# Batch 1's gate and hidden products as seven block products in place of eight, for two unit blocks and two token chunks at a time

## The diff under test

For batch 1 (chunks 2 and 3) two blocks of hidden units, two blocks of input channels and two chunks form a 2 by 2 by 2 product of blocks. Eight block products and their sums (24 matmuls of 512 columns) become seven block products of sums of blocks (21 matmuls), by the Winograd form of Strassen's scheme, once for the gate ("G") and once for the hidden product ("H") in each of four groups. The sums of weight blocks (4 for each of the two matrices) and of token blocks (4) are made on VectorE while batch 0's units run, each with its own high part (ScalarE; for the tokens VectorE) and low part (VectorE). Seven products land in four banks, and VectorE puts them together in five additions for each G or H; the low part of the hidden value moves from GpSimd to VectorE. Output matmuls ("O") keep their number and stand between G and H; the two chunks' outputs are accumulated at the same time, two 256-column blocks to a bank, and their residual additions stand together at the end.

```diff
-        ffn_units = [(c, ht) for c in range(NCH) for ht in range(HT)]
+        ffn_units = [(c, ht) for c in range(BCH) for ht in range(HT)]
         fin = ([("F", 0), ("at", 2), ("F", 1), ("F", 2), ("WO", 2, 0), ("WO", 2, 1), ("F", 3), ("SC", 2), ("last",),
-                ("at", 3), ("F", 4), ("F", 5), ("y_T", 2, 0), ("y_T", 2, 1), ("WO", 3, 0), ("WO", 3, 1), ("F", 6),
-                ("SC", 3), ("F", 7), ("y_T", 3, 0), ("y_T", 3, 1)]
-               + [("F", n) for n in range(8, len(ffn_units) + OUT_LAG)])
+                ("at", 3), ("sum", 0, 0), ("F", 4), ("sum", 0, 1), ("F", 5), ("y_T", 2, 0), ("y_T", 2, 1), ("WO", 3, 0),
+                ("WO", 3, 1), ("sum", 0, 2), ("F", 6), ("SC", 3), ("sum", 0, 3), ("F", 7), ("y_T", 3, 0), ("y_T", 3, 1)]
+               + [step for i in range(2 * SUMS) for step in [
+                   ("sum", 1, i) if i < SUMS else ("turn", i - SUMS), ("F", 8 + i)]]
+               + [("G", 0), ("F", 16), ("H", 0), ("F", 17)]
+               + [step for g in range(1, GROUPS) for step in [
+                   ("G", g), ("O", g - 1, 0, 2), ("H", g), ("O", g - 1, 2, 4)]] + [("O", GROUPS - 1, 0, 4)])
...
+        BLOCKS = ((0, 0), (1, 1), (1, 0), (0, 1))
+        BLOCK_BUF = (1, 2, 0, 3)
...
+            def copy_first(g, w):
+                i = 2 * g + w
+                act.wait_ge(product_filled, PRODUCTS * i + 1)
+                if i < 2:
+                    act.wait_ge(sum_lo_ready, 2 * SUMS)
+                else:
+                    act.wait_ge(added, ADDS * (i - 1))
+                nc.scalar.activation(partial[w][:, :], psum[:, A_BANK, :], ACT.Copy).then_inc(first_copied, 1)
+            def gate_silu(g, k):
+                i = 2 * g
+                if BLOCKS[k] == (0, 0):
+                    act.wait_ge(product_filled, PRODUCTS * i + 5)
+                    if g:
+                        act.wait_ge(h_made, block_no(g - 1, k))
+                    src = psum[:, A_BANK, :]
+                else:
+                    act.wait_ge(added, ADDS * i + (0, 3, 4, 5)[k])
+                    src = silu_g[k][:, :]
+                nc.scalar.activation(silu_g[k][:, :], src, ACT.Silu).then_inc(silu_done, 1)
+            def high_block(g, k):
+                act.wait_ge(h_made, block_no(g, k))
+                if g:
+                    act.wait_ge(block_used, block_no(g - 1, k))
+                elif k < 2:
+                    act.wait_ge(h_used, BCH * (HT - 1))
+                else:
+                    wait_filled(act, "out", BCH - 1, CT - 1)
+                nc.scalar.activation(h_hi[BLOCK_BUF[k]][:, :], h_f[k], ACT.Copy).then_inc(block_hi_ready, 1)
...
+                elif what == "G":
+                    g = rest[0]
+                    copy_first(g, 0)
+                    gate_silu(g, 0)
+                    gate_silu(g, 1)
+                    if g:
+                        high_block(g - 1, 2)
+                        high_block(g - 1, 3)
+                    gate_silu(g, 2)
+                    gate_silu(g, 3)
+                elif what == "H":
+                    g = rest[0]
+                    copy_first(g, 1)
+                    for k in range(2 if g < GROUPS - 1 else len(BLOCKS)):
+                        high_block(g, k)
...
+            def sum_weights(w, k):
+                s0, s1, s2, s3 = (space(i) for i in range(4))
+                if w == 0 and k == 0:
+                    dve.wait_ge(pv_done, NSTEP)
+                if k == 0:
+                    whole(s0, w, 1, 0)
+                    link(whole(s1, w, 1, 1))
+                    last = nc.vector.tensor_tensor(s1, s0, s1, ALU.add)
+                elif k == 1:
+                    link(whole(s2, w, 0, 0))
+                    last = nc.vector.tensor_tensor(s3, s1, s2, ALU.subtract)
+                elif k == 2:
+                    last = nc.vector.tensor_tensor(s0, s2, s0, ALU.subtract)
+                else:
+                    dve.wait_ge(sum_lo_ready, SUMS * w + 3)
+                    link(whole(s2, w, 0, 1))
+                    last = nc.vector.tensor_tensor(s2, s2, s3, ALU.subtract)
+                last.then_inc(sum_made, 1)
...
+            def sum_tokens(k):
+                b11, b12, b21, b22 = y_first[:, 0, :], yn_f[:, 0, :], y_first[:, 1, :], yn_f[:, 1, :]
+                if k == 0:
+                    for c in range(BCH, NCH):
+                        for kt in range(KT):
+                            wait_evacuated(dve, "y_T", c, kt)
+                    dve.wait_ge(yn_lo_ready, len(norm_no))
+                    wait_filled(dve, "WO", NCH - 1, 1)
+                    ins = nc.vector.tensor_tensor(b11, b12, b11, ALU.subtract)
+                elif k == 1:
+                    nc.vector.tensor_tensor(b12, b22, b12, ALU.subtract).then_inc(turn_made, 1)
+                    ins = nc.vector.tensor_tensor(b22, b22, b11, ALU.subtract)
+                elif k == 2:
+                    ins = None
+                else:
+                    ins = nc.vector.tensor_tensor(b21, b21, b22, ALU.subtract)
+                if ins is not None:
+                    ins.then_inc(turn_made, 1)
+                hi, lo = token_sum(k)
+                dve.wait_ge(turn_made, (1, 3, 3, 4)[k])
+                nc.vector.tensor_copy(hi, turn_space(k)).then_inc(turn_hi_ready, 1)
+                dve.wait_ge(turn_hi_ready, k + 1)
+                nc.vector.tensor_tensor(lo, turn_space(k), hi.bitcast(f32), ALU.subtract).then_inc(turn_lo_ready, 1)
...
+            def second(i):
+                dve.wait_ge(first_copied, i + 1)
+                dve.wait_ge(product_filled, PRODUCTS * i + 2)
+                nc.vector.tensor_tensor(partial[i % 2][:, :], psum[:, B_BANK, :], partial[i % 2][:, :], ALU.add
+                                        ).then_inc(added, 1)
+                dve.wait_ge(product_filled, PRODUCTS * i + 3)
+                dve.wait_ge(added, ADDS * i + 1)
+                nc.vector.tensor_tensor(third[:, :], psum[:, C_BANK, :], partial[i % 2][:, :], ALU.add).then_inc(added, 1)
+            def add_22(i, dst):
+                dve.wait_ge(product_filled, PRODUCTS * i + 4)
+                dve.wait_ge(added, ADDS * i + 2)
+                nc.vector.tensor_tensor(dst, psum[:, D_BANK, :], third[:, :], ALU.add).then_inc(added, 1)
+            def add_21(i, dst):
+                dve.wait_ge(product_filled, PRODUCTS * i + 6)
+                nc.vector.tensor_tensor(dst, psum[:, C_BANK, :], partial[i % 2][:, :], ALU.add).then_inc(added, 1)
+            def add_12(i, dst):
+                dve.wait_ge(product_filled, PRODUCTS * i + 7)
+                nc.vector.tensor_tensor(dst, psum[:, D_BANK, :], partial[i % 2][:, :], ALU.add).then_inc(added, 1)
+            def hidden(g, k, src):
+                dve.wait_ge(silu_done, block_no(g, k))
+                nc.vector.tensor_tensor(h_f[k], src, silu_g[k][:, :], ALU.mult).then_inc(h_made, 1)
+            def low_block(g, k):
+                dve.wait_ge(block_hi_ready, block_no(g, k))
+                nc.vector.tensor_tensor(h_lo[BLOCK_BUF[k]][:, :], h_f[k], h_hi[BLOCK_BUF[k]][:, :].bitcast(f32),
+                                        ALU.subtract).then_inc(block_lo_ready, 1)
+            def hidden_rest(g):
+                dve.wait_ge(added, ADDS * (2 * g + 2))
+                hidden(g, 2, h_f[2])
+                hidden(g, 3, h_f[3])
+            def gate_blocks(g):
+                i = 2 * g
+                second(i)
+                add_22(i, silu_g[1][:, :])
+                if g == 1:
+                    low_block(0, 0)
+                    low_block(0, 1)
+                if g:
+                    hidden_rest(g - 1)
+                if g:
+                    dve.wait_ge(h_made, block_no(g - 1, 2))
+                add_21(i, silu_g[2][:, :])
+                if g:
+                    dve.wait_ge(h_made, block_no(g - 1, 3))
+                add_12(i, silu_g[3][:, :])
+                if g:
+                    low_block(g - 1, 2)
+                    low_block(g - 1, 3)
+            def hidden_blocks(g):
+                i = 2 * g + 1
+                second(i)
+                if g == 0:
+                    dve.wait_ge(h_lo_ready, len(ffn_units))
+                add_22(i, h_f[1])
+                dve.wait_ge(product_filled, PRODUCTS * i + 5)
+                hidden(g, 0, psum[:, A_BANK, :])
+                dve.wait_ge(added, ADDS * i + 3)
+                hidden(g, 1, h_f[1])
+                add_21(i, h_f[2])
+                add_12(i, h_f[3])
+                if g:
+                    low_block(g, 0)
+                    low_block(g, 1)
+                if g == GROUPS - 1:
+                    hidden_rest(g)
+                    low_block(g, 2)
+                    low_block(g, 3)
...
+                if what == "O":
+                    if rest[0] == GROUPS - 1 and rest[1] == 0:
+                        for c in range(BCH, NCH):
+                            dve.wait_ge(x12_ready, c + 1)
+                            for tt in range(CT):
```

(169 more changed lines are left out.)

23 lines of the change are left out of this document (16 added, 7 removed).

## The program it belongs to

```python
def _swiglu(x, gate_w, hid_w, out_w):           # gate_w, hid_w: (1024, 256), out_w: (256, 1024)
    return jax.nn.silu(x @ gate_w.T) * (x @ hid_w.T) @ out_w.T
...
    x = x + _attention(_tc_rmsnorm(x, t, g1w, g1b, b1w, b1b), Wq, Wk, Wv, Wo)
    return x + _swiglu(_tc_rmsnorm(x, t, g2w, g2b, b2w, b2b), gate_w, hid_w, out_w)
```

## Where the time went without the edit

| what | value |
|---|---|
| time, median of 3 runs | 543.65 us (538.74 to 548.27) |
| profiled execution, own time | 539.16 us |
| its span in the trace | 537.4 us |
| TensorE busy (weight loads apart) | 525.8 us, 98% of the span |
| VectorE busy | 386.3 us, 72% |
| ScalarE busy | 367.8 us, 68% |
| GpSimd busy | 158.1 us, 29% |
| share of L1222 in the chain that ended last | 31% |
| granted TensorE clock in that execution | 1.0, so the 2.4 GHz level |

### Its profile

The page is one execution under the profiler, slowest core; times in us unless marked ns, Lnnn a source line. Parts: engine busy times, 40 slices in busy tenths (PEclk is TensorE's granted clock), DMA queues, the critical chain, the costliest instruction groups (busy, mean ns, idle before and its releaser), DMA issues.

```text
span 537.4 us, 10421 instructions
## 1 busy us (share of the span) xinstructions
PE 525.8 (98%) x4176; PEld 294.3 (55%) x4176; DVE 386.3 (72%) x430; ACT 367.8 (68%) x698; POOL 158.1 (29%) x163
## 2 busy tenths in 40 slices
PE   8899999999999999999999999999999999999997
PEld 7685653333333333344343333332268988888887
DVE  5737899999999999997979999995525431121212
ACT  3557458998998998987979988999964432232222
POOL 5128522122032220033310010102745742223322
PEclk9999999999999999999999999999999999999999
DMA  5478995012623513302400700000000010010101
GB/s 213 164 227 298 242 291 171 13 56 74 117 59 87 111 51 76 70 23 59 84 14 15 140 13 22 17 14 23 22 14 9 1 40 1 2 40 0 41 0 40
DMA packets 23446, 39.67 MB, mean 74 GB/s; under 512 B 7437, under 2 KB 10125, under 8 KB 23397
## 3 DMA queue, kind: packets, MB, share of 16 engines
q1 hardware_dynamic: 21140, 32.18, 21.9%
q10 hardware_dynamic: 2256, 6.82, 4.7%
HBM read 21.58 MB, written 15.07 MB: 68 GB/s over the span
## 4 chain that ended last, share of the span: by engine, by line
PE 89%; DVE 5%; ACT 3%; DMA 1%; issue 1%; ACTq 0%; POOL 0%; DVEq 0%
PE psum L1222 31%; PE psum L1240 29%; PE psum L1343 25%; DVE nmax L1056 2%; PE psum L1370 1%; ACT prob L918 1%; PE psum L1199 1%; DVE xs L1048 1%; PE psum L1323 1%; DMA scr_qk<-qk_parts 1%; DMA qc<-in_coef 1%; PE psum L1307 1%; PE psum L1279 1%; ACT qk_parts L835 0%; ACTq L529 0%
## 5 line engine op out<-in xcount | busy, mean ns | idle before, releaser
L1056 DVE TENSOR_REDUCE nmax<-psum 128x1 f32<-128x1024 f32 x256 | 309.2, 1221 | 21.7 <-PE psum L1240 21.7
L925 ACT ACTIVATE prob<-psum 128x512 f32<-128x512 f32 x456 | 246.2, 597 | 29.7 <-PE psum L1307 7.4
L1240 PE MATMUL psum<-k_st,q_st 48*128 48x512 f32 x512 | 176.9, 445 | 1.1 <-DVE nmax L1056 0.8
L1307 PE MATMUL psum<-q_st,k_st 50*128 50x512 f32 x456 | 166.5, 445 | 0.4 <-DMA q_st<-scr_max 0.4
L1343 PE MATMUL psum<-prob,v_sb 128*17 128x256 f32 (+1 forms) x1928 | 157.3, 398 | 1.2 <-ACT prob L918 0.4
L1240 PEld LDWEIGHTS psum<-k_st,q_st 48*128 48x128 f32 x512 | 73.3, 184 | 101.6 <-DVE nmax L1056 83.9
L1183 DVE TENSOR_TENSOR h_f<-psum,silu_g 128x512 f32<-128x512 f32 x32 | 22.1, 690 | 84.1 <-PE psum L1222 75.6
L1343 PEld LDWEIGHTS psum<-prob,v_sb 128*17 128x17 f32 x1928 | 32.0, 95 | 82.1 <-ACT prob L925 67.9
L973 ACT ACTIVATE silu_g<-psum 128x512 f32<-128x512 f32 x32 | 19.1, 596 | 75.0 <-PE psum L1222 75.0
L1307 PEld LDWEIGHTS psum<-q_st,k_st 50*128 50x128 f32 x456 | 69.1, 184 | 2.2 <-issue 0.8
L791 POOL TENSOR_TENSOR h_lo<-h_f,h_hi 128x512 fp32r<-128x512 f32 x32 | 41.3, 1292 | 76.4 <-ACT h_hi L948 76.4
(11 more groups left out here) (112 smaller groups left out, 559.8 us busy)
## 6 DMA issues: line engine op xcount, KB each, us to landing
scr_qk<-qk_parts SPq DMA_DIRECT2D x16, 512.0 KB, 3.9
k_st<-scr_qk SPq DMA_DIRECT2D x12, 384.0 KB, 6.4
q_st<-scr_qk SPq DMA_DIRECT2D x12, 384.0 KB, 8.9
scr_qk<-qk_parts SPq DMA_DIRECT2D x16, 256.0 KB, 5.1
f_raw<-in_ft ACTq DMA_DIRECT2D x6, 512.0 KB, 3.8
attn<-ot SPq DMA_DIRECT2D x64, 32.0 KB, 2.0
x_t<-in_xt SPq DMA_DIRECT2D x3, 512.0 KB, 3.2
out_x<-attn SPq DMA_DIRECT2D x3, 512.0 KB, 2.9
```

The costliest lines, as they stand in the source:

```text
L925: nc.scalar.activation(prob_of(s, *HEAD_ORDER[h]), e_bank("S", s, h), ACT.Exp).then_inc(e_used, 1)
L1056: nc.vector.tensor_reduce(out=nmax[:, b, e, pair, t:t + 1], in_=max_slot(item), axis=AX.XY, op=ALU.max, negate=True).then_inc(max_used, 1)
L1240: return nc.tensor.matmul(max_slot(item)[:, half, :], q_st[g % SLOTS][rows, pair, lt * P:(lt + 1) * P], k_st[g % SLOTS][rows, pair, half * ...
L1307: nc.tensor.matmul(e_bank("S", s, i), k_st[g % SLOTS][rows, pair, kt * P:(kt + 1) * P], q_st[g % SLOTS][rows, pair, half * HALF:(half + 1) ...
```

## Measured

Run time went up by 1.4%.

The changed kernel takes 548.9 us (median of 6 runs, 547.4 to 557.6) where the kernel before takes 543.3 (538.7 to 548.3): 1.0136 times, 95% interval 1.0088 to 1.0184. The ratio and its interval are taken over the executions in the fast state alone, so it is not the quotient of the two medians. The changed kernel is slower by 1.4%, which is clear of the noise and less than 2%. The forecast was 540.5.

A forecast was written before the change was run, and what follows sets the result against it. The prediction took TensorE as the limit in the feed-forward part. It summed -5.5 + 0.5 + 0.5 + 1.5 = -3 us, from 543.65 to about 540.5 us (0.6% faster), with 535 to 547 us as the range.

The forecast's parts named there:

- matmuls removed: Feed-forward products: 3 of 24 wide matmuls fewer in each of eight, 24 x 0.23 = 5.5 us saved on the last-ending chain.
- waits inside the products: Sixth and seventh block products wait for additions, with about half a microsecond of slack: few stalls, some 0.5 us in all.
- weight and token sums: About 35 VectorE operations, some 24 us, mostly in VectorE's idle time; may delay one last attention step: 0.5 us.
- end of the kernel: Last H's 13 VectorE operations against 2.9 us of cover, then two chunks' additions and stores together: about 1.5 us more.
- VectorE's 12.4 us against TensorE's 15.4: Work per group: 18 VectorE operations at 0.69 us against TensorE's 42 x 0.23 + 48 x 0.12; TensorE stays the limit.
- the rival that put 2.5 us of waiting into each of the four groups: VectorE's queue order limits each group, TensorE waiting 2.5 us in each of four: about 548 us; no separate chance given.
- My 0.69 us for each operation: Price per VectorE operation in a group's additions, multiplications and low parts: 18 operations at 0.69 us make 12.4 us.

## Afterwards

### Why the prediction was wrong

Forecast was 0.6% faster, as the sum -5.5 (matmuls removed) + 0.5 (waits inside the products) + 0.5 (weight and token sums) + 1.5 (end of the kernel). Measured was 1.4% slower. Three of the four terms were nearly right; the third was too small by a factor of 25 and carries the result. Below, units are counted from 0, and a turn is the time from the start of one unit's multiplication on VectorE to the start of the next one's.

- **24 wide matmuls less, -5.5 us; 0.5 us of waits inside the products.** Right, with about 0.2 us of waits. From the start of the last batch 0 unit's multiplication to the start of the last matmul it took 71.1 us before and 65.8 after, 5.3 us less. The chain of waits of the changed kernel runs through this part without leaving TensorE:

```profile
462.33 76.80 PE psum L1516 x450
...
539.22 1.40 DVE attn L1468 x4
540.61 0.04 issue
540.66 0.76 DVE attn L1468 x2
541.41 0.33 DVEq L74
541.74 0.33 DVE attn L1468
```

- **In each of the four groups of block products VectorE's 12.4 us against TensorE's 15.4 would not become the limit.** Right; TensorE waited for less than a microsecond in this part, and the rival that put 2.5 us of waiting into each of the four groups did not come about. That its 548 us lies near the measured 548.9 is chance: the time was lost ahead of the groups.
- **The end, +1.5 us.** Right. From the last matmul's start to the end of the span 3.1 us became 4.6: eight additions in a row in place of four, and a store of 512 KB beside four of 128 KB, which landed after 3.0 us in place of 1.8.
- **The weight and token sums fall where VectorE is idle for most of the time, and may at most delay one of the attention's last steps: +0.5 us.** This is the step that failed. The weight sums cost 12.5 us: with them left out the stretch from unit 2 to unit 15, which had grown from 61.7 to 74.2 us, takes 61.7 again, and the kernel takes 535.1 us where the one before takes 538.9. The token sums, which stayed in, cost nothing. The place that the prediction named, the attention's last steps, was where most was lost; the size was wrong. VectorE was indeed idle there, 35.4% busy from 412 to 462 us before. But its idle time was the wait for the unit's next product, and the work put into it is work that the unit's next step must stand behind. The sums entered two queues that are served in order, ahead of the SiLU and the multiplication that TensorE's output stage needs. I had priced them as load; they acted as latency in a loop between VectorE, ScalarE and TensorE.

**The cause of the measured outcome:** the weight sums made the loop multiplication, sum, rounded copy on ScalarE, SiLU, multiplication longer than the 4.2 us that TensorE needs for a unit of batch 0. Behind the attention a turn with a sum took 4.4 to 5.0 us, and among the attention's last steps the turn from unit 6 to 7 went from 4.2 to 7.4 us. TensorE, which had been busy for all 50 us from 412 to 462 us, stood still for 8.5 of them. With the weight sums left out it is busy for all 50 again. Two things make the turn long, and each was taken away alone. With ScalarE's copy moved behind SiLU, all work kept, 6.5 of the 12.5 us came back. With GpSimd's low part of the hidden value cut from 512 to 8 columns, 5.2 us came back. With both, 11.5; the longest piece outside TensorE in that kernel's chain is one sum in the attention's last steps, which took 2.9 us in place of 0.7 beside a long addition of GpSimd.

**GpSimd holds up VectorE.** My 0.69 us for each operation came from a multiplication that reads PSUM. The sums read two tensors in SBUF, and whenever one started just after GpSimd's low part of 1.3 us it took 1.76 to 1.80 us; without the long GpSimd operation 0.70. The Trainium skill, "SBUF — State Buffer", section "Who interferes with whom", says that a VectorE instruction with two SBUF inputs contends with a GpSimd instruction that reads SBUF, that the ports they share are an exclusive lock, and that the order of issue decides which of the two waits. This case's traces agree (0.68 to 0.70 us free, 1.74 to 1.80 behind an operation of 1.28, 2.88 behind one of 2.85). The longest case, in the changed kernel's timelines of VectorE and GpSimd:

```profile
427.57 2.88 DVE L1307 TENSOR_TENSOR partial<-third,partial 128x512 f32<-128x512 f32 x1
```
```profile
427.06 2.85 POOL L774 TENSOR_TENSOR x<-x,attn 128x1024 f32<-128x1024 f32 x1
```

**The place counts.** The four gate sums, among the last attention steps, cost 10.3 us alone, the four hidden ones, behind them, 2.8. In the changed kernel the whole loss stands at unit 8: from unit 3 to unit 8, where the attention's last steps are, it took 38.0 us where the kernel before took 25.5, and from unit 8 to unit 15 29.2 where that took 29.3. The three sums behind unit 8 delayed the multiplications by another 2.8 us up to unit 12, and this was made up by unit 15 (units 11 to 15 took 14.8 us, where before they took 16.7). A late multiplication is made up as long as TensorE itself has not stood still for it: with the hidden sums alone the multiplications were up to 5.8 us late, TensorE stood still for 1.8 of the 50 us from 412 to 462, and 2.8 us were left. With the gate's sums alone TensorE stood still for 6.1 of these 50 us, and the units behind, without any sum, took 4.2 us each and made up nothing.

**The clock fell for a moment, but the stretch shows no price for it.** In three us in which TensorE was busy for 0.91, its granted clock fell to half, and stayed there for 3.4 us. The changed kernel's windows (length, then busy us of TensorE, its weight loads, VectorE, ScalarE and GpSimd with their instructions, TensorE's granted clock, DMA share, GB/s):

```profile
436.00:437.00 1.00, 0.91 (x8) 0.67 (x7) 0.96 (x2) 0.00 (x0) 0.00 (x0) 1.00 0.00 0
437.00:438.00 1.00, 0.00 (x0) 0.00 (x0) 0.78 (x2) 0.15 (x1) 0.00 (x0) 1.00 0.00 0
438.00:439.00 1.00, 0.00 (x0) 0.00 (x0) 0.01 (x1) 1.00 (x3) 0.00 (x0) 0.78 0.00 0
439.00:440.00 1.00, 0.98 (x2) 0.83 (x3) 0.69 (x1) 1.00 (x2) 0.44 (x1) 0.50 0.00 0
440.00:441.00 1.00, 1.00 (x4) 0.77 (x3) 0.15 (x1) 0.82 (x2) 0.84 (x1) 0.50 0.00 0
441.00:442.00 1.00, 1.00 (x4) 0.81 (x3) 1.00 (x3) 0.00 (x0) 0.64 (x1) 0.51 0.00 0
```

The first seven wide matmuls behind it, from 439.02 to 442.09 us, took 3.1 us where seven at 0.23 take 1.6. But from 431.0 to 462.3 us the chain that ended last goes through VectorE, ScalarE and GpSimd and not through TensorE. In the kernel with GpSimd's low part cut short, which ran at the full clock throughout, the same turn (unit 7 to 8) took 7.11 us where it took 7.08 here, and that kernel still lost 7.3 us. So the 12.5 us are not owed to the clock.

What is not separated: how the 5.2 us with the short low part divide. In two turns behind the attention (units 8 to 9 and 10 to 11) the turn fell by 1.09 us, from 4.91 to 3.82 and from 5.04 to 3.95, where VectorE's low part of a sum fell by about 1.1 and the chain runs through VectorE and ScalarE alone: there it is VectorE's shorter operation. In the turn from unit 6 to 7 it fell by 1.06 us with no sum held up, as GpSimd came to its step in the attention's norm a microsecond earlier. In the turn from unit 4 to 5 it fell by 1.06 us too, where VectorE's low part was held up and the chain goes through GpSimd's low part into TensorE; which of the two carried it stays open.

### What to carry to other kernels

Idle time of an engine is room for more work only if the work fits between two steps of the chain that uses this engine: for each queue that is served in order, add the new operations to the turn of the loop and compare the turn with the limiting engine's pace, rather than busy time with busy time. Put an operation that waits for another engine behind, not ahead of, the operation that the limiting engine needs next; that alone was worth 6.5 us here. Look at the place too: four such sums cost 10.3 us beside the attention's last steps and 2.8 behind them. And price a two-input VectorE operation in SBUF by what GpSimd does at that moment: here 0.7, 1.8 or 2.9 us.

### What the runs showed of the hardware

- VectorE's subtraction and addition of 512 columns with both inputs in SBUF: 0.68 to 0.70 us, 1.74 to 1.80 us when GpSimd's 1.28 us operation started just before, 2.88 us beside one of 2.85. GpSimd's 1.28 us operation kept its length where it came first. Its residual addition took 2.85 us where it had taken 2.40 before, as it started 0.6 us ahead of the end of one of VectorE's low parts, and a low part of its own that started 0.2 us behind one of VectorE's took 1.67 us in place of 1.30. So either holds the other up.
- The granted clock of TensorE fell to the 1.2 GHz level 1.7 us into a standstill of 2.1 us, ahead of which it had stood still for 1.2 and 0.6 us, and was back at the 2.4 GHz level 3.4 us later. A gap of 2.9 us from 416 to 419 us, with TensorE busy ahead of it, had not made it fall; nor had, with GpSimd's low part cut short, one of 2.1 us with one of 0.6 us ahead of it.
- The same fall came in two of the eight traced executions between 77 and 100 us, in code that is the same in all kernels: 0.50 from 80 to 90 us with the gate's sums alone, 0.59 with both edits, 1.00 in the kernel before. TensorE had been busy for 1.55 and 1.18 of the 2.5 us from 75 to 77.5 us in these two; with 1.46 of 2.5 us, where the copies stand behind SiLU, it did not fall. No experiment here tells why. The slower executions of the kernel before have a lower mean granted clock too (0.978 at 549.2 us, 1.00 at 538.5); where it fell in them no trace shows.
